# Edge attention of a typed graph transformer: one edge per partition with one-hot products and scans over transposed scores, nodes in their own order

### What does this kernel compute?

```python
k = typed_linear(x, ntype, Wk); q = typed_linear(x, ntype, Wq); v = typed_linear(x, ntype, Wv)
k_j, q_i, v_j = (k[src], q[dst], v[src])
kw = rel_apply(k_j, etype, Watt)                       # per head and relation
a = (kw * q_i).sum(-1) * pri[:, etype].T / SQRT_D
ex = jnp.exp(a - segment_max(a, dst)[dst])
alpha = ex / (segment_sum(ex, dst)[dst] + 1e-16)
agg = segment_sum(alpha[..., None] * rel_apply(v_j, etype, Wmsg), dst)
out = silu(typed_linear(agg, ntype, Wa))
al = sigmoid(skip[ntype])[:, None]
x = layernorm(out * al + x * (1.0 - al)) * g + b
```

### Which lines change?

An edge takes one partition: the 100000 edges fill 784 tiles of 128, in 49 groups of 16 tiles a layer, with three gather buffers. For each tile a one-hot matrix of its destinations (relative to the tile's first) is built; its transpose spreads the 128 queries of a window of that tile over the edges, and the matrix itself sums weights and weighted values. A second product per tile sums the segments that begin tiles. Scores of 16 tiles are transposed to one tile of 128 by 128 and scanned both ways for the segment maxima, in two rounds, with the tiles' ends carried across the group. Nodes keep their own order (25 tiles): typed products run over all 8 types with inputs masked by type. The sorting by type, the building of rows of 4 edges and the final scatter are gone. Cut to its core:

```diff
-ROW_TILES = 4
-GROUPS = -(-(BLOCKS + NODES) // GR)
+GT, QT = 16, 4
+EP, KT = 98, 8
+TILES = EP * KT
+GROUPS = TILES // GT
+UNIT = 3
...
         @block.sync
+def edge_loads(l, e, first):
+    G = l * GROUPS + e.g
+    if not first:
+        sp.wait_ge(s_prod, START + CHUNKS * (G - 2))
+        sp.wait_ge(s_rq, START + CHUNKS * (G - 1))
+    sp.dma_start(slot_idx[e.b][:, :], codes[:, ds(e.g * GT, GT)]).then_inc(s_idx_in[e.b], 16)
+    for t in range(GT):
+        base = sp.value_load(bases[0:1, ds(e.g * GT + t, 1)])
+        sp.dma_start(window[e.u][:, t, :], q_table[ds(base, P), :]).then_inc(s_win_in[e.u], 16)
+    if not first:
+        sp.wait_ge(s_diff, START + G - 1)
+    for k in range(2):
+        sp.dma_start(resets[e.u][:, k, :], reset_rows[k].rearrange("(g t e) -> g t e", t=GT, e=P)[ds(e.g, 1)].rearrange("o t e -> (o t) e")
+                     .unsqueeze(1).broadcast_to([GT, HEADS, P])).then_inc(s_reset_in[e.u], 16)
...
         @block.gpsimd
-def gathers(l, g, half, u, first):
-    pool.wait_ge(s_idx_in[u], 16 * (l * part_uses(u) + half + 1))
-    for k in range(SLOTS):
-        if k in (0, SLOTS // 2):
-            if not first:
-                pool.wait_ge(s_half_used[k * 2 // SLOTS], START + l * GROUPS + g - 1)
-            turn_counted()
-        pool.indirect_dma_start(out=lines[:, u, k, :], out_offset=None, in_=line_table[0:NODES * NODE_LINES, :],
-                                in_offset=bass.IndirectOffsetOnAxis(ap=slot_idx[u][:, k:k + 1], axis=0)
-                                ).then_inc(s_kv_in[u], 16)
+def gathers(l, e, first):
+    G = l * GROUPS + e.g
+    pool.wait_ge(s_idx_in[e.b], 16 * (l * uses3(e.b) + e.uses3 + 1))
+    for j in range(CHUNKS):
+        if not first:
+            pool.wait_ge(s_agg, START + UNITS * (G - 3) + USED[j])
+        pool.sem_inc(s_turns, 1)
+        for t in range(j * QT, (j + 1) * QT):
+            pool.indirect_dma_start(out=lines[:, e.b, t, :], out_offset=None, in_=line_table,
+                                    in_offset=bass.IndirectOffsetOnAxis(ap=slot_idx[e.b][:, t:t + 1], axis=0)
+                                    ).then_inc(s_lines_in[e.b][j], 16)
+def last_rows_gathered(l):
+    for k in range(PARTS):
+        pool.wait_ge(s_row_out[k], DMA_START + 16 * GROUPS * (l + 1))
+    for u in range(2):
+        pool.wait_ge(s_first_out[u], DMA_START + 16 * uses2(u) * (l + 1))
+    for t in range(NT):
+        pool.indirect_dma_start(out=last_rows[:, t, :], out_offset=None, in_=row_table,
+                                in_offset=bass.IndirectOffsetOnAxis(ap=row_i[:, t:t + 1], axis=0)).then_inc(s_lr_in[t // BT], 16)
...
         @block.tensor
-def row_queries(l, g, half, u):
-    pe.wait_ge(s_win_in[u], 16 * ROW_TILES * (l * part_uses(u) + half + 1))
-    pe.wait_ge(s_spread, l * GROUPS + g + 1)
-    pe.wait_ge(s_prod, START + l * GROUPS + g)
-    for t in range(ROW_TILES):
-        mm = pe.matmul(bank(0, P, t * P, (t + 1) * P), spread[:, t, :], window[u][:, t, :], start=True, stop=True)
-    mm.then_inc(s_rq, 1)
...
+    def typed(b):
+        n = l * NB + b
+        w = len(tiles_of(b)) * P
+        inputs = masked[b % 2]
+        if n > 0:
+            pe.wait_ge(s_kvc, n)
+        for t in range(TYPES):
+            pe.wait_ge(s_mask, TYPES * n + t + 1)
+            for k in range(2):
+                mm = pe.matmul(bank(1 + k, P, 0, w), weights[:, t, k, :], inputs[:, t, 0:w], start=(t == 0), stop=(t == TYPES - 1))
+        mm.then_inc(s_kv, 1)
+        if n > 0:
+            pe.wait_ge(s_qc, n)
+        if l == 0 and b == INDEXED + 1:
+            pe.wait_ge(s_pos, 1)
+        for j in range(w // P):
+            for t in range(TYPES):
+                mm = pe.matmul(bank(3, P, j * P, (j + 1) * P), inputs[:, t, j * P:(j + 1) * P], weights[:, t, 2, :],
+                               start=(t == 0), stop=(t == TYPES - 1))
+        mm.then_inc(s_q, 1)
...
+def onehots_transposed(l, e, j):
+    G = l * GROUPS + e.g
+    pe.wait_ge(s_hot, CHUNKS * G + j + 1)
+    pe.wait_ge(s_stc, START + CHUNKS * G + j - 1)
+    for t in range(QT):
+        mm = pe.transpose(bank(4 + j % 2, P, t * P, (t + 1) * P), hot[e.u][:, j * QT + t, :], ident[:, :])
+    mm.then_inc(s_st, 1)
+def edge_queries(l, e, j):
+    G = l * GROUPS + e.g
+    if j == 0:
+        pe.wait_ge(s_win_in[e.u], 16 * GT * (l * uses2(e.u) + e.uses2 + 1))
+    pe.wait_ge(s_stc, START + CHUNKS * G + j + 1)
+    pe.wait_ge(s_prod, START + CHUNKS * G + j - 1)
+    for t in range(QT):
+        mm = pe.matmul(bank(j % 2, P, t * P, (t + 1) * P), spread[j % 2][:, t, :], window[e.u][:, j * QT + t, :], start=True, stop=True)
+    mm.then_inc(s_rq, 1)
+def scores_transposed(l, e):
+    G = l * GROUPS + e.g
+    pe.wait_ge(s_sum, CHUNKS * (G + 1))
+    pe.wait_ge(s_first, START + G)
+    pe.transpose(scores_t, score[e.u].rearrange("p t h -> p (t h)"), ident[:, :]).then_inc(s_sct, 1)
+def ends_to_rows(l, e):
+    G = l * GROUPS + e.g
+    pe.wait_ge(s_seg, G + 1)
+    pe.wait_ge(s_pv, START + CHUNKS * G)
+    pe.matmul(end_rows, head_sel[:, :], end_cols.rearrange("p k t -> p (k t)"), start=True, stop=True).then_inc(s_rowt, 1)
+def starts_to_columns(l, e):
+    G = l * GROUPS + e.g
+    pe.wait_ge(s_rows, G + 1)
+    pe.matmul(init_cols.rearrange("p (k t) -> p k t", k=2), head_rows[:, :, :].rearrange("h t i -> h (t i)"),
+              both[:, :, 0:GT], start=True, stop=True).then_inc(s_cols, 1)
+def probabilities_back(l, e):
+    G = l * GROUPS + e.g
+    pe.wait_ge(s_prob, G + 1)
+    pe.transpose(prob.rearrange("p t h -> p (t h)"), prob_t, ident[:, :]).then_inc(s_pt, 1)
+    pe.matmul(shrink_row, shrink, ident[0:HEADS, 0:HEADS], start=True, stop=True).then_inc(s_shr, 1)
+def summed(l, e):
+    G = l * GROUPS + e.g
+    pe.wait_ge(s_cs, START + G + 1)
+    for t in range(GT):
+        unit = t // UNIT
+        if t % QT == 0:
+            pe.wait_ge(s_pv, START + CHUNKS * G + t // QT + 1)
+        if t % UNIT == 0:
+            pe.wait_ge(s_sums, START + UNITS * G + unit - 1)
+        weighted = lines[:, e.b, t, AT_SUMS:LINE]
+        at = t % UNIT * SUMS
+        pe.matmul(bank(2 + unit % 2, P, at, at + SUMS), hot[e.u][:, t, :], weighted, start=True, stop=True)
+        if t == 0:
+            pe.matmul(first_sums, same[e.u][0:1, 0, :], carried, start=True, stop=False, skip_group_check=True)
+        mm = pe.matmul(first_sums, same[e.u][:, t, :], weighted, start=False, stop=(t == GT - 1), skip_group_check=True)
+        if t % UNIT == UNIT - 1 or t == GT - 1:
+            mm.then_inc(s_agg, 1)
+    def turn(e, d):
+        onehots_transposed(l, e, 0)
+        scores_transposed(l, d)
+        onehots_transposed(l, e, 1)
+        edge_queries(l, e, 0)
+        ends_to_rows(l, d)
+        onehots_transposed(l, e, 2)
+        starts_to_columns(l, d)
+        edge_queries(l, e, 1)
+        probabilities_back(l, d)
+        onehots_transposed(l, e, 3)
+        edge_queries(l, e, 2)
+        edge_queries(l, e, 3)
+        summed(l, d)
...
         @block.scalar
+def exponentials(l, e):
+    G = l * GROUPS + e.g
+    act.wait_ge(s_diff, START + G + 1)
+    act.activation(prob_t, diff, ACT.Exp).then_inc(s_prob, 1)
+def probabilities_copied(l, e):
+    G = l * GROUPS + e.g
+    act.wait_ge(s_pt, G + 1)
+    act.activation(lines[:, e.b, :, AT_SUMS:HID], prob, copy).then_inc(s_pc, 1)
+    act.wait_ge(s_shr, G + 1)
+    act.activation(factor, shrink_row, ACT.Exp, scale=-1.0).then_inc(s_fac, 1)
+    def unit_copied(unit):
+        n = min(UNIT, GT - unit * UNIT)
+        act.wait_ge(s_agg, START + UNITS * G + unit + 1)
+        if unit % 2 == 0:
+            act.wait_ge(s_row_out[unit // 2], DMA_START + 16 * G)
+        act.activation(out_rows[:, unit * UNIT:unit * UNIT + n, :],
+                       ps[:, 2 + unit % 2, 0:n * SUMS].rearrange("p (t c) -> p t c", c=SUMS), copy).then_inc(s_sums, 1)
...
         @block.vector
...
+def masks(source, out_ap, b, ready, n):
+    w = len(tiles_of(b)) * P
+    for t in range(TYPES):
+        dve.scalar_tensor_tensor(out=out_ap[:, t, 0:w], in0=type_row[:, b * BN:b * BN + w], scalar=float(t), in1=source[:, 0:w],
+                                 op0=ALU.is_equal, op1=ALU.mult).then_inc(ready, 1)
+def onehots(l, e, first):
+    G = l * GROUPS + e.g
+    for j in range(CHUNKS):
+        if not first:
+            dve.wait_ge(s_agg, START + UNITS * (G - 2) + USED[j])
+        dve.tensor_tensor(hot[e.u][:, j * QT:(j + 1) * QT, :], iota_row[:, :].unsqueeze(1).broadcast_to([P, QT, P]),
+                          rel[:, ds(e.g * GT + j * QT, QT)].unsqueeze(2).broadcast_to([P, QT, P]), ALU.is_equal).then_inc(s_hot, 1)
+def first_segments(l, e):
+    dve.tensor_tensor(same[e.u], rank[:, ds(e.g * GT, GT)].unsqueeze(2).broadcast_to([P, GT, GE]),
+                      tile_base[:, ds(e.g, 1), :].broadcast_to([P, GT, GE]), ALU.is_equal)
+def scored(l, e, j):
+    G = l * GROUPS + e.g
+    part = slice(j * QT, (j + 1) * QT)
+    keys = lines[:, e.b, part, 0:HID]
```

(299 more changed lines are left out.)

1490 lines of the change are left out of this document (508 added, 982 removed).

### What did one profiled run look like?

One profiled execution on the slowest core, in us unless ns is written; L12 is line 12 of the kernel. 1 busy time (PEld: TensorE's weight loads), 2 busy tenths in 40 slices (PEclk: granted clock), 3 DMA queues, 4 the chain that ended last, 5 costly groups with the idle time before them and its releaser, 6 DMA issues.

```text
span 3119.4 us, 31793 instructions
## 1 busy us (share of the span) xinstructions
PE 1316.7 (42%) x7804; PEld 1150.9 (37%) x7805; DVE 2071.8 (66%) x2970; ACT 545.5 (17%) x888; POOL 2031.8 (65%) x2108
## 2 busy tenths in 40 slices
PE   0563344444444444443358244444434443444222
PEld 0221344444444444443223244444434443444111
DVE  1233678777777777776653477777777787777455
ACT  0231111111111111111235011111111111111111
POOL 5555777777777777776412777777777777775332
PEclk9886666666666666666579666666666666666555
DMA  6255555555555555553125555555555555544111
GB/s 161 84 206 180 149 150 152 156 157 146 152 156 159 149 155 150 151 152 74 28 117 232 153 148 149 153 157 149 152 154 151 147 154 156 157 144 117 35 31 44
DMA packets 311751, 434.07 MB, mean 139 GB/s; under 512 B 78385, under 2 KB 217415, under 8 KB 305438
## 3 DMA queue, kind: packets, MB, share of 16 engines
q0 software_dynamic: 101472, 294.76, 31.5%
q1 hardware_dynamic: 152168, 108.30, 12.7%
q10 hardware_dynamic: 58080, 30.65, 3.2%
HBM read 337.72 MB, written 113.38 MB: 145 GB/s over the span
## 4 chain that ended last, share of the span: by engine, by line
POOL 42%; issue 22%; PE 12%; DVE 12%; DMA 6%; SPq 3%; ACT 1%; DVEq 0%; POOLq 0%; ACTq 0%
POOL lines L714 38%; DMA lines<-line_table,slot_idx 4%; PE ps L917 3%; DVE lines L1418 2%; DVE area L1423 2%; PE ps L854 2%; PE ps L899 2%; PE ps L834 1%; PE ps L909 1%; DMA area<-row_table,last_idx 1%; PE ps L806 1%; POOL markers L662 1%; POOL area L689 1%; POOL last_table L679 1%; DMA line_table<-area,slot_node 1%
## 5 line engine op out<-in xcount | busy, mean ns | idle before, releaser
L714 POOL DMA_INDIRECT lines<-line_table,slot_idx x1760 | 1708.8, 971 | 601.1 <-issue 563.9
L899 PE MATMUL ps<-area 128*128 128x128 f32 x880 | 228.3, 441 | 1324.4 <-DVE area L1408 1277.5
L899 PEld LDWEIGHTS ps<-area 128*128 128x128 f32 x880 | 196.0, 328 | 1336.0 <-DVE area L1408 1240.8
L1418 DVE TENSOR_TENSOR lines<-lines,ps 128x2048 f32<-128x2048 f32 x110 | 251.6, 2287 | 513.5 <-DMA lines<-line_table,slot_idx 513.5
L917 PEld LDWEIGHTS ps<-ident,lines 128*128 128x128 f32 x3520 | 515.9, 236 | 0.5 <-issue 0.5
L917 PE MATMUL ps<-ident,lines 128*128 128x128 f32 x3520 | 514.1, 316 | 0.0
L1478 DVE TENSOR_TENSOR_SCAN area<-area 128x512 f32<-128x512 f32 x220 | 270.8, 1272 | 13.8 <-DVE area L1472 11.8
L1464 DVE TENSOR_TENSOR lines<-lines,ps 128x1024 f32<-128x1024 f32 x220 | 257.2, 1209 | 0.0
L1423 DVE TENSOR_REDUCE area<-lines 128x128 f32<-128x2048 f32 x110 | 251.5, 2286 | 3.8
L1116 ACT ACTIVATE out_rows<-ps 128x512 f32<-128x512 f32 x110 | 65.7, 597 | 917.7 <-PE ps L934 917.7
L1094 ACT ACTIVATE ps<-area 128x128 f32<-128x128 f32 x110 | 30.9, 281 | 958.6 <-DVE area L1432 958.6
(11 more groups left out here) (215 smaller groups left out, 1864.7 us busy)
## 6 DMA issues: line engine op xcount, KB each, us to landing
area<-row_node SPq DMA_DIRECT2D x220, 256.0 KB, 3.7
row_table<-out_rows ACTq DMA_DIRECT2D x110, 272.0 KB
area<-line_table SPq DMA_DIRECT2D x440, 64.0 KB
lines<-line_table,slot_idx POOLq DMA_INDIRECT x1760
x_slots<-scratch SPq DMA_DIRECT2D x1, 2064.0 KB, 17.4
emb_all<-x_slots SPq DMA_DIRECT2D x1, 2064.0 KB, 16.3
area<-x_slots SPq DMA_DIRECT2D x8, 256.0 KB, 2.6
slot_idx<-codes SPq DMA_DIRECT2D x110, 8.0 KB, 2.2
```

The costliest lines, as they stand in the source:

```text
L714: pool.indirect_dma_start(out=lines[:, u, k, :], out_offset=None, in_=line_table[0:NODES * NODE_LINES, :], in_offset=bass.IndirectOffsetOn ...
L899: mm = pe.matmul(bank(0, P, t * P, (t + 1) * P), spread[:, t, :], window[u][:, t, :], start=True, stop=True)
L1418: dve.tensor_tensor(keys.rearrange("p (t k) d -> p t k d", k=EB), keys.rearrange("p (t k) d -> p t k d", k=EB), ps[:, 0, :].rearrange("p ( ...
```

### How fast was the old version?

| | us |
|---|---|
| median of 3 runs | 3122.9 (3120.01 to 3124.74) |
| profiled execution | 3121.19, span 3119.4 |
| PE / PEld / DVE / ACT / POOL busy | 1316.7 / 1150.9 / 2071.8 / 545.5 / 2031.8 |

### What was expected?

Edge stages were to be bound by a loop of about 22 us a group, close above the gathers' 21; -120 - 19 + 50 + 20 - 45, about -115, and some 20 less for smaller gaps gave 2990 us, range 2850 to 3190.

### What happened to the run time?

The edit cost 13.7% of the run time.

The changed kernel takes 3550.84 us (3550.15 to 3554.44, 4 runs) where the kernel before took 3123.82 us beside it: a ratio of 1.137 (95% interval 1.134 to 1.139), slower by 427 us.

| | before | predicted | after |
|---|---|---|---|
| start to first gather | 293.6 | 275 | 312.4 |
| edge stage, layer 1 | 1172.2 | 1095 | 1326.5 |
| output stage and second node stage | 256.5 | 326 | 361.7 |
| edge stage, layer 2 | 1171.4 | 1095 | 1322.1 |
| last output stage | 225.7 | 181 | 225.6 |

A forecast was written before the change was run, and what follows sets the result against it.

The forecast's parts named there:

- The gathers set the pace before: Edge stages: GpSimd's 1760 gathers at 1.31 us set the pace; 49 groups for 55 cut a stage from about 1155 to 1030.
- smaller gaps between gathers with deeper buffers: Gathers in the edge stages: deeper buffers leave smaller gaps, saving some 20 us.
- The sums at 0.25 us a product, 8 us a group: Edge stage on TensorE: a group's 32 sums, at 0.25 us a product, take 8 us at the end of a loop.
- The loop at 22 us a group: Edge stage: sums, transposed scores, scans with exchanges, exponentials and weighting take 20 to 24 us a group, 22 likely.
- Two edge stages at 1095 us: Both edge stages: 1095 us each with fill and drain, together saving about 120 us.
- The clock as the way to slower: Edge-stage sums: TensorE's lower clock doubles their 8 us, loop 26 us a group, then 3300 us; slower overall 0.23.
- The node stages: Masked projections and relations: 190 us a layer, 70 more; removed sorting pays in the first layer, the second costs 50.
- The last output stage, 45 us less: Last output stage: a serial 25 us a batch before; gathering ahead and needing no scatter saves 45 us.
- the first output stage: Output stage after the first layer: masks and eight-fold products add 20 us.

### Why was the prediction wrong?

**The main cause.** The change was forecast to make the kernel faster, 2990 us, and made it 427 us slower, 3550.8 us. In the edge stage each tile of 128 edges is summed by two products on TensorE, one with a stationary operand (the weights loaded ahead of a product) of 128 columns, one with 17. They alternate, and at each change the next weight load waits until the product before has nearly ended: a tile takes 0.76 us. With the second operand widened to 128 columns, number and order of products unchanged, a tile takes 0.46 us, and the kernel 3147.5 us. Those 403 us are 94% of the 427 us by which the change is slower, and the largest part of the 561 us between forecast and result; another 118 us are stages around the edges that came out longer than forecast. Done three of a kind at a time, the same products gave 3249.3 us. Half of 0.76 less 0.46, about 0.15 us, is lost at each change; the 30 changes between the first and the last tile of a group make 4.5 us, and the sums measured 4.4 us less (12.1 and 7.7 us). The Trainium skill, "TensorEngine Tiling (Array Packing)", Key Properties, says that changing the tiling mode, not just the tile, drains TensorE. The loss at each change is what such a drain would make, but no run here shows that an operand of 17 columns counts as a mode of its own.

**The gathers set the pace before: right.** The trace gave 1.31 us a gather and 21 us a group of 16. A gather still takes 0.95 us and 0.30 of issue. With the second products of the sums left out, the kernel falls to that pace, 20.1 us a group and 2950.5 us, so the saving of 49 groups for 55 is there, behind a longer loop. A further 20 us were forecast from smaller gaps between gathers with deeper buffers, without a row to say so. In the kernel without the second products the two stretches of gathers were 1011.6 and 996.7 us, where 49/55 of those before make 1019 each, so about that much is there too; that the buffers are the reason is not shown.

**The sums at 0.25 us a product, 8 us a group: the step that failed.** The price was taken from 16 products that all had operands of one shape, and carried over to products whose shape alternates. It held for the shape it came from: 7.7 us with both operands of 128 columns. As built it was 12.1 us, at the end of a loop that nothing hides.

**The loop at 22 us a group: right but for the sums.** It was 26.0 us as built and 21.75 us with the wide operand; the part outside the sums measured 12.8 and 13.0 us. The forecast named no times for the scans and exchanges in it, so what came right is their total; what sets those 13 us was not tested. Two edge stages at 1095 us were forecast, some 1112 from the first gather to the last sums; with the wide operand they took 1133 and 1113, as built 1326 and 1322.

**The clock as the way to slower: wrong in cause, near in size by luck.** The strongest way to slower was to be TensorE's lower clock, which would double the 8 us of sums, make the loop 26 us and the time 3300. The loop was 26.0 us, but during the sums the granted clock was 0.94 to 1.00 in 96 of 98 groups, and 1.00 is the level of 2.4 GHz. In the last group of each layer it was 0.50, the level of 1.2 GHz, and there the sums took 20.7 us. Outside the sums it was 0.87 over the 13 us to the next sums: the last query products of a group, which follow waits of TensorE of 1.8 and 1.2 us, took 3.02 us for eight where four had taken 1.16. By estimate the clock cost at most 0.13 of those 13 us, 1.7 us, not 4. The sum was off too: doubling 8 us in a loop of 22 makes 30, not 26, and even 4 us on 98 groups are 390 us, which on 2990 make 3380.

**The node stages: right in kind, too small.** The first gather was forecast at 275 us and came at 312.4; output and second node stage were forecast 70 us longer and were 105. The masked products came out nearly as forecast (22 us a batch of four tiles, measured 21.1), though the price named for them, 0.89 us for the three projections of a tile with one type, makes 28 for four tiles and eight types. The relation products (5.7 us) and the copies of lines between them (2.4 us) make the 8 us that were forecast. What was missed are mainly the masks of the next batch, 3.8 us on the chain: a batch took 34.6 us where 30 were forecast. With the products run for one type of eight the kernel took 3310.8 us, 240 less. These stages are why the kernel with the wide operand, whose edge stages together take 98 us less than before and the rest 124 us more, still ends 19 us later than the kernel before that ran beside it (3147.5 and 3128.1 us).

**The last output stage, 45 us less: wrong.** It took 225.6 us against 225.7. The gathers did go ahead of it, but masks (4.9 us a batch) and eight-fold products (9 to 10 us) went into its serial chain, which the sum had charged to the first output stage and not to this one. With the products run for one type of eight it took 188.6 us.

### What carries over to other kernels?

A product's price depends on its neighbours: take it from a row where the stationary operands follow each other in the same shapes. Where small and full operands share TensorE, as these float32 products of 17 and 128 columns did, try putting those of one shape together, or widening the small ones to the full shape and ignoring the extra rows. When a kernel is paced by one engine, removing work there pays only down to the next loop, so size that loop with its slowest link as built.

### What did the runs show that was not expected?

Loading 128 columns instead of 17 in every second product made the sums shorter, 7.7 us for 12.1, and the kernel 403 us faster. The narrow product saves nothing by itself either: among its like its records start 0.116 us apart, as those of 128 columns do. The waste is not visible in the busy share: the changed kernel shows TensorE busy for all of the 11.50 us of its sums, since records of products overlap the lost time. What shows it is the distance between starts, 0.76 us against 0.46.
